# A graph network layer with two expert banks: norm, router and shared feed-forward merged into one block, edge batches moved into the expert tiles, a third of their weighting on ScalarE

### What does this kernel compute?

```python
x = x + gnn(layernorm(x), edge_index, ...)
# _L0_ffn_ref on layernorm(x), 1250 x 512:
shared = gelu(x2 @ Ws1 + bs1) @ Ws2 + bs2                      # 512 -> 256 -> 512
y = shared + bank(x2, Wr_sp, ...) + bank(x2, Wr_fq, ...)
# bank: top-1 router over 8 experts
logits = x2 @ Wr + br
probs  = softmax(logits); expert = argmax(probs); gate = probs[expert]
h   = gelu(einsum('ecd,edf->ecf', buf, W1) + b1)               # rows sorted by expert
out = einsum('ecf,efd->ecd', h, W2) + b2
# _L1_gnn_ref of the second layer, from the edges' weighting gate:
exp_e = exp(weighting_gate - m)
out0 = segment_sum(atten_e[:, None] * Mfeat[dst], src)
out1 = segment_sum(atten_e[:, None] * Mfeat[src], dst)
```

### What does the change do?

- Norm, router, routing and shared feed-forward are one block. ScalarE normalizes (scale and shift of an activation), TensorE transposes, VectorE copies out of PSUM; the router follows by chunks of two tiles. No edge batch is left in the router; the first is made behind the routing, and chunks 2 to 4 of the shared feed-forward take two each (6 in all).
- The third weighted part of every batch is made by ScalarE, with six activations of 128x128, from a float32 rest of the weight. A semaphore of its own (hot_last) says that it is done.
- Two batches stand at the head of the first bank (one ahead of its first tile, one within its start), none ahead of the second. Each bank takes 23 in 15 tiles, in turns of one and two (46 in all). The batches use four PSUM banks there, not two.
- Five experts' W2 are loaded ahead of the third block, into memory of their own; b1 and the other three behind the scatter.

```diff
-        part = sb(top, "part", [P, 3, Q, SUB, 2], BF16)
+        part = sb(top, "part", [P, 2, Q, SUB, 2], BF16)
+        last_part = sb(top, "last_part", [P, Q, SUB])
...
+                if weighted:
+                    self.hot_last, = sems(ctx, "hot_last" + tag)
...
-                    after(dve, self.hot, self.steps * b)
+                    after(dve, self.hot, 2 * b)
+                    after(dve, self.hot_last, b)
...
-                    for m in range(3):
+                    for m in range(2):
                         dve.wait_ge(self.rows, 2 * b + 2)
                         after(dve, self.cells, self.steps * (b - 1) + (m + 1))
                         weigh(dve, self.hot_w[:, m, :, :], src, m, q, PAIR).then_inc(self.hot, 1)
-                        if m > 0:
-                            between(m - 1)
+                        between(m)
                 else:
                     hk.then_inc(self.hot, self.steps)
                     between(1)
+
+            def last_parts(self, act, b):
+
+                act.wait_ge(self.rows, 2 * b + 1)
+                after(act, self.cells, self.steps * b)
+                for r in range(PAIR * SUB):
+                    weight = last_part[:, ds(PAIR * b + r // SUB, 1), r % SUB:r % SUB + 1].rearrange("p a j -> p (a j)")
+                    made = act.activation(self.hot_w[:, 2, r, :], self.hot_src[:, 0, r, :], ACT.Copy, scale=weight)
+                made.then_inc(self.hot_last, 1)
...
-                pe.wait_ge(self.hot, self.steps * b + (s + 1))
+                if self.weighted and s == 2:
+                    pe.wait_ge(self.hot_last, b + 1)
+                else:
+                    pe.wait_ge(self.hot, (2 if self.weighted else self.steps) * b + (s + 1))
...
-            FIRST_B, SHARED_B, TILE_B = NC, 2, 1
-            _left = Q // PAIR - FIRST_B - SHARED_B * (NC - 1) - 2 * TILE_B * (ST - 2)
-            BANK_B = 8, _left - 8
-            assert min(BANK_B) >= 0
-            b_bank = [FIRST_B + SHARED_B * (NC - 1)]
-            b_bank.append(b_bank[0] + BANK_B[0] + TILE_B * (ST - 2))
+            SHARED_B, SHARED_FROM = 2, 2
+            BANK_B = 2, 0
+            PEELED = (2, 1, 2), (2, 1, 2)
+            BODY = (1, 2, 1, 2), (1, 2, 1, 2)
+            ROUNDS = [(ST - 2 - len(PEELED[b])) // len(BODY[b]) for b in range(2)]
+            IN_TILES = [sum(PEELED[b]) + ROUNDS[b] * sum(BODY[b]) for b in range(2)]
+            b_bank = [SHARED_B * (NC - SHARED_FROM)]
+            b_bank.append(b_bank[0] + BANK_B[0] + IN_TILES[0])
+            assert all(len(PEELED[b]) + ROUNDS[b] * len(BODY[b]) == ST - 2 and sum(BODY[b]) % 2 == 0 for b in range(2))
+            assert b_bank[1] + BANK_B[1] + IN_TILES[1] == Q // PAIR
+
+            def expert_tiles(eng, b, tile):
+
+                at = b_bank[b] + BANK_B[b]
+                n = len(PEELED[b])
+                for k in range(n):
+                    first = at + sum(PEELED[b][0:k])
+                    tile(k + 1, first, PEELED[b][k], first % 2, b == 1 and k + 2 == ST - 1)
+                at += sum(PEELED[b])
+                last = b == 1
+
+                def body(i, last=False):
+                    for k in range(len(BODY[b])):
+                        tile(i * len(BODY[b]) + (1 + n + k), i * sum(BODY[b]) + (at + sum(BODY[b][0:k])), BODY[b][k],
+                             (at + sum(BODY[b][0:k])) % 2, last and k == len(BODY[b]) - 1)
+                with eng.Fori(0, ROUNDS[b] - last) as i:
+                    body(i)
+                if last:
+                    body(ROUNDS[b] - 1, True)
...
+            W2_EARLY, W2_ROW, B1_SIZE, X_SIZE = 5, 4 * 2 * D, 4 * NE * FF, 4 * NT * D
+            REST = W2_EARLY * W2_ROW + 2 * X_SIZE
+            AREA = REST + 21632
+            area = sb(g2, "area", [P, AREA // 4 + 8])
+            area_at = (nc.sbuf_base - 4 * (AREA // 4 + 8) + 31) // 32 * 32
+
+            def part_of_area(first, last):
+                return Room(area_at + first, last - first)
+            w2_room = part_of_area(0, NE * W2_ROW + B1_SIZE)
+            W2, b1 = w2_room("W2", [P, NE * 2 * D]), w2_room("b1", [P, NE * FF])
+            assert NE * W2_ROW + B1_SIZE <= W2_EARLY * W2_ROW + X_SIZE
...
+                def _(sp):
+                    sp.dma_start(wr[:, :, :], a["router_w"].rearrange("(k p) e -> p k e", p=P)).then_inc(rw_in, 16)
+                    sp.dma_start(br[:, :], a["router_b"]).then_inc(rw_in, 16)
                     sp.dma_start(ws1[:, :, :], a["ws1"].rearrange("(k p) f -> p k f", p=P)).then_inc(sw_in, 16)
                     sp.dma_start(ws2[:, :, :], a["ws2"].rearrange("(f p) d -> p f d", p=P)).then_inc(sw_in, 16)
                     sp.dma_start(bias2[:, :], a["b2_all"]).then_inc(bias2_in, 16)
                     load_w1(sp, 0)
-                norm_phase("2", Xn=Xn, XT=XT, sync=early, have_stats=True,
-                           pool=lambda pool: pool.memset(A[:, :, :], 0.0).then_inc(a_cleared, 1))
-
-                LT = sb(ctx2, "LT", [2 * NE, NP])
-                HS = sb(ctx2, "HS", [P, 2, CH])
-                L = sb(ctx2, "L", [P, 2 * NT, NE])
-                ex = sb(ctx2, "ex", [P, 2 * NT, NE])
-                hotx = sb(ctx2, "hotx", [P, 2 * NT, NE])
-                col = sb(ctx2, "col", [P, 4, 2 * NT])
-                rev = sb(ctx2, "rev", [P, NE])
-                real = sb(ctx2, "real", [P, 1])
-                tri = sb(ctx2, "tri", [P, P])
-                run = sb(ctx2, "run", [P, NT + 1, 2 * NE])
-                thresholds = sb(ctx2, "thresholds", [P, NT])
-                tiles_gt = sb(ctx2, "tiles_gt", [P, 2 * NE, NT])
-                tiles = sb(ctx2, "tiles", [P, 2, NE])
-                start = sb(ctx2, "start", [P, 2, NE + 1])
-                start_row = sb(ctx2, "start_row", [P, 2 * NE])
-                slotf = sb(ctx2, "slotf", [P, 2 * NT])
-                tile_no = sb(ctx2, "tile_no", [1, ST])
-                past = sb(ctx2, "pastt", [1, ST, NE])
-                chosen = sb(ctx2, "chosen", [1, 2, ST])
-                (rmm, rT, lt, step, expd, hot_ready, prefix, slots_ready, s1, hs, s2, xadd,
-                 rconst, tri1) = sems(
-                    ctx2, "router_mm", "logits_turned", "logits", "route_step", "route_exp",
-                    "hot_ready", "prefix_mm", "slots_ready", "shared1_mm", "shared_h",
-                    "shared2_mm", "shared_added", "route_consts", "tri_ones")
-                block = ctx2.enter_context(nc.Block())
+                    load_w2(sp, 0, range(W2_EARLY))
+
+                    sp.wait_ge(scattered, 2 * NT * 16)
+                    sp.dma_start(b1[:, :], a["b1_sp"].rearrange("e f -> (e f)").unsqueeze(0).to_broadcast(
+                        [P, NE * FF])).then_inc(b1_in, 16)
+                    load_w2(sp, 0, range(W2_EARLY, NE))
...
-                    pe.wait_ge(sw_in, 64)
+                    def turn(t):
+                        pe.wait_ge(normed, t + 1)
+                        after(pe, saved, t - RING + 1)
+                        for k in range(KD):
+                            tr = pe.transpose(PS[t % RING][:, k * P:(k + 1) * P], Xn[:, t, k * P:(k + 1) * P], ident[:, :])
+                        tr.then_inc(xposed, 1)
 
                     def router(c):
-                        after(pe, lt, c)
+                        pe.wait_ge(saved, TPC * c + TPC)
+                        after(pe, lt, c - 1)
                         for k in range(KD):
-                            if k:
-                                graph.multiply(pe, c, k - 1, c % 2)
-                            m = pe.matmul(PS[6][0:2 * NE, 0:CH], wr[:, k, :], XT[:, k, ds(c * CH, CH)],
+                            m = pe.matmul(PS[4 + c % 2][0:2 * NE, 0:CH], wr[:, k, :], XT[:, k, ds(c * CH, CH)],
                                           start=(k == 0), stop=(k == KD - 1))
                         m.then_inc(rmm, 1)
-                    for c in range(NC):
+                    for t in range(4):
+                        turn(t)
+                    pe.wait_ge(rw_in, 32)
+                    router(0)
+                    for c in range(1, NC):
+                        if c < NC - 1:
+                            turn(TPC * c + 2)
+                            turn(TPC * c + 3)
                         router(c)
                     pe.wait_ge(lt, NC)
                     for t in range(NT):
                         m = pe.transpose(PS[7][:, 2 * NE * t:2 * NE * (t + 1)], LT[:, t * P:(t + 1) * P], ident[0:2 * NE, 0:2 * NE])
                     m.then_inc(rT, 1)
-
-                    def shared(c, edges=None):
+                    pe.wait_ge(sw_in, 32)
+
+                    def shared_up(c, edges=None):
                         after(pe, hs, 2 * c)
                         for f in range(2):
                             for k in range(KD):
                                 if edges is not None and k:
-                                    graph.multiply(pe, edges + f, k - 1, (FIRST_B + f) % 2)
```

(159 more changed lines are left out.)

74 lines of the change are left out of this document (37 added, 37 removed).

### Where does the old version spend its time?

One profiled execution on the slowest core, in us unless ns is written; L12 is line 12 of the kernel. 1 busy time (PEld: TensorE's weight loads), 2 busy tenths in 40 slices (PEclk: granted clock), 3 DMA queues, 4 the chain that ended last, 5 costly groups with the idle time before them and its releaser, 6 DMA issues. The chain is left out here.

```text
span 903.7 us, 13482 instructions
## 1 busy us (share of the span) xinstructions
PE 758.2 (84%) x4069; PEld 549.8 (61%) x4070; DVE 523.4 (58%) x1206; ACT 226.2 (25%) x456; POOL 84.9 (9%) x109
## 2 busy tenths in 40 slices
PE   4998986999999973858867899979997699987786
PEld 2655544776678773335546677657774577765554
DVE  4488886492302577765665566666661675276432
ACT  3511113213121112020000233323333475011231
POOL 7000000000000004017000110100002320000000
PEclk9999995999999975997975999999999699999799
DMA  9900000000300007005060673533223420200011
GB/s 321 395 2 1 1 1 1 1 1 0 114 1 1 0 1 234 3 35 192 0 243 25 205 246 119 169 101 103 93 100 126 152 66 1 94 0 1 23 43 48
DMA packets 40196, 73.71 MB, mean 82 GB/s; under 512 B 3711, under 2 KB 13763, under 8 KB 40026
## 3 DMA queue, kind: packets, MB, share of 16 engines
q1 hardware_dynamic: 35010, 57.18, 18.1%
q0 software_dynamic: 4736, 15.49, 5.4%
q10 hardware_dynamic: 408, 0.50, 0.2%
HBM read 47.65 MB, written 25.51 MB: 81 GB/s over the span
## 5 line engine op out<-in xcount | busy, mean ns | idle before, releaser
L361 PE MATMUL PS<-hot_key_a,hot_w_a 128*128 128x160 bf16 x972 | 99.6, 248 | 31.7 <-DVE A L324 29.2
L361 PEld LDWEIGHTS PS<-hot_key_a,hot_w_a 128*128 128x128 bf16 x972 | 81.3, 105 | 64.5 <-issue 25.5
L202 DVE TENSOR_TENSOR hot_w_a<-hot_src_a,part 128x768 bf16<-128x768 bf16 x162 | 88.2, 555 | 23.4 <-PE PS L361 14.7
L462 PE MATMUL PS<-XT,w_gate 128*128 128x256 f32 x320 | 83.6, 388 | 1.8 <-ACT G L469 1.8
L480 PE MATMUL PS<-w_gnn,XT 128*128 128x512 f32 x160 | 78.3, 618 | 2.0 <-DMA w_gnn<-in_gnn_w 2.0
L1498 PE MATMUL PS<-W,xgT 128*128 x272 | 67.6, 392 | 1.5 <-ACT xgT L1582 1.5
L1513 PE MATMUL PS<-W,hT 128*128 x136 | 65.4, 603 | 1.6 <-ACT hT L1591 1.6
L462 PEld LDWEIGHTS PS<-XT,w_gate 128*128 128x128 f32 x320 | 55.5, 190 | 8.3 <-ACT G L469 2.2
L361 PEld LDWEIGHTS PS<-hot_key_c,hot_src_c 128*128 128x128 bf16 x324 | 26.5, 102 | 48.3 <-DVE hot_key_c L195 28.5
L1498 PEld LDWEIGHTS PS<-W,xgT 128*128 128x128 f32 x272 | 50.1, 194 | 7.8 <-issue 2.2
L361 PE MATMUL PS<-hot_key_c,hot_src_c 128*128 128x160 bf16 x324 | 41.5, 245 | 13.2 <-DVE hot_key_c L195 12.7
(11 more groups left out here) (270 smaller groups left out, 1288.8 us busy)
## 6 DMA issues: line engine op xcount, KB each, us to landing
routed<-zeros SPq DMA_DIRECT2D x2, 4352.0 KB, 25.7
xg<-routed SPq DMA_DIRECT2D x34, 256.0 KB, 2.6
expert_out<-yo SPq DMA_DIRECT2D x34, 256.0 KB, 2.0
W<-in_W_sp SPq DMA_DIRECT2D x16, 512.0 KB, 8.6
X<-in_x SPq DMA_DIRECT2D x8, 512.0 KB, 5.4
W<-in_W_fq SPq DMA_DIRECT2D x8, 512.0 KB, 4.4
W<-in_W_fq POOLq DMA_DIRECT2D x8, 512.0 KB, 6.3
w_gnn<-in_gnn_w SPq DMA_DIRECT2D x2, 1024.0 KB, 13.1
```

The lines of the kernel that those rows point to most:

```text
L202: return dve.tensor_tensor(to.rearrange("p r (m t) -> p r m t", t=2), hot.rearrange("p r (m t) -> p r m t", t=2), pairs(part[:, m, :, :, : ...
L361: mm = pe.matmul(self.bank(i, p)[:, 0:KW], rows[:, r, :], self.hot_key[:, p, r, :], start=(j == 0 and (s == 0 or not self.weighted)), stop ...
L462: m = pe.matmul(PS[4 + g % 2][:, 0:CH], w_gate[l][:, k, g * P:(g + 1) * P], XT[:, k, ds(c * CH, CH)], start=(k == 0), stop=(k == KD - 1))
```

### How long did it take before?

| what | value |
|---|---|
| measured time, median of 3 runs | 906.92 us (904.49 to 909.62) |
| the profiled execution's own time | 905.49 us |
| its span in the profile | 903.7 us |
| TensorE matmuls busy | 758.2 us, 84% |
| VectorE busy | 523.4 us, 58% |
| ScalarE busy | 226.2 us, 25% |
| norm block, its table load (L252) starts at | 342.8 us |
| router's logits turned (L1276), first start | 385.4 us |
| slots ready (L1383) at | 400.6 us |
| last add of the shared feed-forward (L1400) starts at | 457.21 us |
| the 8 batches ahead of the first bank start at | 458.37 us |
| first transpose of an expert tile (L1487) starts at | 488.3 us |
| ten normalizations on VectorE (L246) | 13.4 us busy, 1411 ns each |
| the norm's 40 transposes (L264) | 7.0 us busy |
| one shared chunk: 16 up passes (L1285), 8 down passes (L1292) | 24.6 us and 20.2 us busy for all five chunks |
| copy of 128x512 from PSUM by ScalarE (L1582) | 571 ns |

### What did the forecast say?

TensorE was taken to set the pace in the expert tiles, VectorE in batches standing alone. Terms -17 - 12 - 24 + 2 + 27 = -24 took 906.92 to about 882 us; likeliest 880, range 864 to 895.

### Faster or slower?

New time over old: 0.9657, so faster.

The changed kernel took 875.13 us (median of 4 runs, 871.8 to 877.29) against 905.7 us of the kernel before in the same comparison (902.76 to 909.62). The ratio is 0.9657, 95% interval 0.9607 to 0.9706: faster by 3.4%. The time forecast was 880 us, with 864 to 895 as range.

What follows compares the result with a forecast made beforehand.

Steps and rivals of the forecast that it cites:

- Norm and router: Table load to turned logits: ScalarE normalizes while TensorE transposes and runs router passes densely; 42.6 to 26 us, 17 less.
- The routing chain: Routing between the turned logits and the slots: it keeps its length, so no change in time.
- Shared feed-forward: Slots to its end: three chunks with batches, not four, the first two partly under the routing; 58 to 46 us, 12 less.
- The batches alone ahead of the first bank: Eight batches took 30 us at a clock of 0.54; one batch and the start remain, about 6 us: 24 less.
- The tiles: Expert tiles: sixteen more batches at 1.41 us of TensorE, 22.6 us, plus 4 us of waiting for ScalarE: 27 more.
- the border of the banks: Without the three batches ahead of the second bank TensorE may stand idle and restart at a lower clock: 2 us more.
- The way to slower that I named: Two-batch tiles: one-hot handed to ScalarE and back, added batches 3 us, copies 1 us late per tile; about 933 us; slower 0.04.

### Why was the prediction right, and which terms were mis-sized?

The outcome was forecast (880 us, measured 875.13), and the kinds of gain and cost were as told, but that the number came so near is partly luck: the gains of the stages were 71.5 us where 53 were forecast, the cost in the banks 42.3 us where 29 was, and the two misses made up for each other. The sum itself came to 882.9 us, written as 882; the 2 us down to 880 were judgment.

**The main cause of the measured 3.4%.** It is idle time of TensorE that went when the stages ahead of the banks were merged and the batches that stood alone moved into the expert tiles. Three steps, each measured by a run, in this order. The merged block of norm, router and shared feed-forward, without the two other parts, brings 20.2 us (883.77 us against 903.99). Moving the batches that stood alone into the expert tiles brings 19.7 us more when VectorE makes all three weighted parts (864.04). Giving the third part to ScalarE then takes 11.1 us back (875.13). The order counts: with one batch in each tile ScalarE's parts cost nothing (880.88 against 883.77 us), and with them in place the move into the tiles is worth 5.8 us. The early load of the experts' W2 and the batches' four PSUM banks were in all of these kernels and weren't measured by themselves. TensorE does the same work; of the 30.3 us between the spans 22.8 are idle time that is gone and 7.5 are busy time, with the mean granted clock at 0.947, where it was 0.925 before.

**Norm and router, forecast -17, measured -22.1 us.** The step was that transposes (7.0 us) and router passes (12.1 us) can follow each other densely while ScalarE normalizes, 26 us with waits. They took 20.5 with the start; the mechanism held and the waits were taken too long. The forecast left out half of what made the old stage slow: in the profile before, ten normalizations at a mean of 1411 ns are in truth nine at 0.54 us and one of 9.29 us, which ended as GpSimd's 10.9 us fill of A ended. With the norm put back on VectorE in the new block TensorE starts at 354.29 us, not 345.24, the stage takes 30.6 us, and the kernel 882.31 us. The Trainium skill states this in "SBUF — State Buffer", Who interferes with whom: a VectorE operation in a mode with two ports and a GpSimd operation hold a shared pair of ports for the whole instruction, and the later one blocks fully. The trace agrees: the norm that started 1.9 us behind the start of the fill ended 0.3 us behind its end, and the same work on ScalarE, which has ports of its own by that page, went on at 0.8 us a tile. That the norm stood because of the fill is read from these times; no run moved the fill alone. Another 10.5 us of the stage come from the batches that left the router: with them moved to the head of the first bank, and nothing else changed, the kernel before has this stage at 32.1 us. 1.5 us (32.1 to 30.6) are left for the merging of the two blocks.

**The routing chain, forecast unchanged, measured -3.7 us.** This term was put at nothing, and that step failed. In the old order TensorE did a whole shared chunk before the two prefix products of the chain; now it does only the first half of one. The chain's wait for them, before and after:

```profile
L1361 DVE TENSOR_TENSOR run<-run,PS 128x16 f32<-128x16 f32 x10 | 1.7, 171 | 4.5 <-PE PS L1300 4.2
```

```profile
L1414 DVE TENSOR_TENSOR run<-run,PS 128x16 f32<-128x16 f32 x10 | 1.7, 170 | 0.9 <-PE PS L1328 0.5
```

**Shared feed-forward, forecast -12, measured -18.2 us.** Two batches fewer and one chunk partly under the routing were counted; the three chunks with batches took 11.3 us each (379.4 to 413.4) where I left them at 13, at a granted clock of 1.00 against 0.88 before. How much of the 18.2 us each of these is worth was not measured. ScalarE's parts did little here: with VectorE making them the stretch took 40.2 us in place of 39.1.

**The batches alone ahead of the first bank, forecast -24, measured -27.5 us.** Right in kind; one batch and the start took 3.0 us where 6 were left for them. The eight ran with gaps, at a clock of 0.54. Moving five more to that place in the kernel before cost 3.7 us for each there and made it slower, 913.42 us against 904.08.

**The tiles, forecast +27 and +2 for the border of the banks, measured +42.3 us.** The mis-sized term is the added batch: 1.41 us of TensorE and 0.25 us of waiting, where a two-batch tile takes 2.46 us more than one with a single batch (7.89 against 5.43 us at the median), 39 us for 16. I had named the wait for ScalarE, but priced it by ScalarE's idle time and not by where its turn lies. Its size was off too: "at most 266 ns" for one part was read from a plain copy out of PSUM, and one activation takes 387 ns, the six 1.86 us from first start to last end where 1.6 were the bound. The six activations can start only when TensorE has used the previous third part; TensorE needs the new one two steps later, and VectorE must not overwrite the one-hot before ScalarE has read it. With one activation in place of six (0.94 us, one weight for all six column blocks, so that the other five are left out) the tile takes 7.20 us and the kernel 860.62 us. With VectorE making the third part the tile takes 7.40 us in the mean, against 8.10, and the first bank starts 2.6 us faster, at full clock (7.0 against 9.7 us to the third tile). These two are 12.4 of the 13.8 us by which the banks are shorter there; outside the five stretches that kernel's profile is 3.4 us longer. ScalarE also carries other waits into the chain. Once, in the changed kernel, a tile's result could not be copied out until the last store had landed, the third part came late, and TensorE, after a wait of 1.49 us, went on more slowly (up products of 3.16 us in place of 1.93):

```profile
443.56 0.58 ACT L1649 COPY yo<-PS 128x512 f32<-128x512 f32 x1 [2.58 <-DMA expert_out<-yo]
...
444.04 1.86 ACT L270 ACTIVATE hot_w_a<-hot_src_a,last_part 128x128 bf16<-128x128 bf16 x6
...
445.96 0.59 PE L329 MATMUL PS<-hot_key_a,hot_w_a 128*128 128x160 bf16 x6 [1.49 <-ACT hot_w_a L270]
446.38 3.16 PE L1546 MATMUL PS<-W,xgT 128*128 x8
```

That tile took 10.04 us. The border of the banks went as forecast: the first transpose of the second bank waits 7.98 us for its load, and the first up products behind it run at half speed, 3.77 us where the kernel before took 1.99. From the first transpose to the third tile's it is 9.1 us against 7.0. The border itself, from the last transpose of the first bank to the first of the second, is 3.2 us longer (21.0 against 17.8), with an added batch of 2.5 us in it. After:

```profile
543.82 1.12 PE L1535 MATMUL PS<-ident,xg 128*128 128x128 f32 x4 [7.98 <-DMA xg<-routed]
545.69 3.77 PE L1546 MATMUL PS<-W,xgT 128*128 x8 [0.76 <-ACT xgT L1635]
```

Before, where three batches filled that wait:

```profile
595.37 0.66 PE L1487 MATMUL PS<-ident,xg 128*128 128x128 f32 x4 [0.46 <-DMA xg<-routed]
596.79 1.99 PE L1498 MATMUL PS<-W,xgT 128*128 x8 [0.76 <-ACT xgT L1582]
```

**The way to slower that I named** was this hand-over, at 3 us for an added batch and 1 us for each tile. The hand-over was there and cost 11 us of the kernel; the added batch cost 2.46 us, and one-batch tiles stayed at 5.43 us.

With one activation an added batch still costs 1.77 us (7.20 against 5.43), with one wait of 0.35 us for VectorE's weighting. An order that removes that wait wasn't tried.

### What carries over to other kernels?

Don't give a part of an operand to an engine because it is idle on average. Ask what it must wait for, and how soon behind it the result is wanted: the same hand-over was free where no tile held more than one batch, and cost 11 us where two followed each other in a tile. Here the work that fills gaps was cheapest where TensorE was already dense; alone, a batch cost 3.2 to 3.7 us at a clock of 0.54 to 0.79, in a tile 1.35 us at best and 1.97 in the mean (6.78 and 7.40 against 5.43 us, with VectorE making all parts). And look at the shortest and longest of a group before using its mean.

### What did the runs show of the hardware?

- A VectorE tensor_scalar of 128x512 float32 from memory to memory took 9.29 us beside a GpSimd memset of 10.9 us and ended 0.3 us behind it; the nine that followed took 0.54 us. VectorE's copies of the same size out of PSUM were not held by the fill: in the changed kernel those that ran beside it took as long as the others (678 to 692 ns for all ten). ScalarE's ten norms, all begun while the fill ran, took 0.8 us each (797 to 812 ns).
- ScalarE needs 0.936 us for one activation of 128x768 bfloat16 and 1.86 us for six of 128x128 (387 ns each, overlapping). The Trainium skill, "ScalarE: Activation LUTs", Rules for kernel authors, gives some 0.3 us for each activation and 0.83 ns for each element: an estimate by it is 0.94 us for the one, which the trace bears out. Back to back the six started 0.295 us apart.
- After the 7.98 us in which TensorE waited at the border of the banks, its granted clock was 0.50, the lower of its two levels (1.2 GHz), in the next 4 us (543.8 to 547.8), and 1.00 again from 550 on. In the kernel before, where batches left no gap above 1.62 us there, it stayed at 1.00.
- At the start of the first bank TensorE had three gaps, of 1.20, 0.81 and 0.76 us, and its clock was 0.50 from 418.0 to 421.8, where it had been 1.00 up to 413. With VectorE making the third part it had gaps of 1.20, 1.01 and 0.76 us in the same place, and kept 1.00 (415 to 428). What decided between the two isn't shown.
